# The eight layer normalisations of a two-layer transformer block: VectorE or GpSimd

### What does this kernel compute?

```python
x = x + _L0_xattn_ref(_layernorm(x, axis=-1), ctx_1024, ctx_1024, ...)   # attention with a learned temperature
x = x + _L0_ffn_ref(_layernorm(x, axis=-1), ...)                         # 8 experts, top 2
x = x + _L1_xattn_ref(ctx_1024, _layernorm(x, axis=-1), mask_BxS2_bk0, ...)
x = x + _L1_ffn_ref(_layernorm(x, axis=-1), ...)                         # 32 experts, top 8
```

### Which lines change?

The `norm` step moves from VectorE's program into GpSimd's. The operation is written as `tensor_scalar` with the mean and rstd as scalars of a partition, where it was `scalar_tensor_tensor` with rstd spread as a tensor. The place of the steps in the order and the semaphores are the same.

```diff
+            def norm(b, k):
+                pool.wait_ge(rstd_ready[b], k + 1)
+                if k:
+                    pool.wait_ge(xnT_done[b], k)
+                for t in range(TB):
+                    last = pool.tensor_scalar(xn[b][:, t, :], X[k][:, TB * b + t, :], mv[:, k, TB * b + t, 0:1],
+                                              rstd[:, k, TB * b + t:TB * b + t + 1], ALU.subtract, ALU.mult)
+                last.then_inc(xn_ready[b], 1)
...
-            def norm(b, k):
-                dve.wait_ge(rstd_ready[b], k + 1)
-                if k:
-                    dve.wait_ge(xnT_done[b], k)
-                for t in range(TB):
-                    last = dve.scalar_tensor_tensor(xn[b][:, t, :], X[k][:, TB * b + t, :], mv[:, k, TB * b + t, 0:1],
-                                                    bc(rstd[:, k, TB * b + t:TB * b + t + 1], [P, D]), ALU.subtract, ALU.mult)
-                last.then_inc(xn_ready[b], 1)
```

More of the change, by code:

```diff
@@ L485, in qkv @@
                                    mhalf[:, 0:4 * TB], ALU.pow).then_inc(rs_ready[b], 1)
-            steps = dict(ctx=ctx_step, keys=keys, stats=stats_step, bias=add_bias, split0=split0, mem=mem, chunk=chunk, qkv=qkv)
+            steps = dict(ctx=ctx_step, keys=keys, stats=stats_step, norm=norm, bias=add_bias, split0=split0, mem=mem, chunk=chunk, qkv=qkv)
             schedule(lambda name, *args: steps[name](*args) if name in steps else None)
@@ L1274, in turn1 @@
                 dve.reciprocal(rden[b][:, i:i + 1], den[b][:, i:i + 1]).then_inc(rden_ready[b], 1)
-            steps = dict(stats=stats_step, norm=norm, turned=turned, ctx=ctx_step, vbd=vbd_step, keys=keys, query=query, tile=tile,
+            steps = dict(stats=stats_step, turned=turned, ctx=ctx_step, vbd=vbd_step, keys=keys, query=query, tile=tile,
                          spread=spread, feats=feats_step, mlp=mlp, temp=temp, back=back, proj=proj, low0=low0,
```

### What does the profiler show before the change?

One profiled execution on the slowest core, in us unless ns is written; L12 is line 12 of the kernel. 1 busy time (PEld: TensorE's weight loads), 2 busy tenths in 40 slices (PEclk: granted clock), 3 DMA queues, 4 the chain that ended last, 5 costly groups with the idle time before them and its releaser, 6 DMA issues.

```text
span 379.0 us, 4655 instructions
## 1 busy us (share of the span) xinstructions
PE 309.8 (82%) x1666; PEld 253.8 (67%) x1666; DVE 228.4 (60%) x621; ACT 136.7 (36%) x241; POOL 113.2 (30%) x115
## 2 busy tenths in 40 slices
PE   2747668989659959699779988999889993969996
PEld 1524346779548956598557877888668893647886
DVE  3867776236453378567786555666975544684551
ACT  1846447433136712122542344644433210222220
POOL 8231002000010007450968453010037551005851
PEclk9986855565558858899989999999999998688999
DMA  8303000003200000000000000000000000000000
GB/s 275 148 1 118 0 3 0 0 2 116 120 0 2 0 2 0 0 2 1 1 0 2 0 3 0 2 1 2 0 0 3 1 2 28 0 0 3 0 2 28
DMA packets 4171, 8.17 MB, mean 22 GB/s; under 512 B 652, under 2 KB 2958, under 8 KB 3764
## 3 DMA queue, kind: packets, MB, share of 16 engines
q1 hardware_dynamic: 3588, 7.11, 5.2%
q10 hardware_dynamic: 512, 0.68, 0.7%
q0 software_dynamic: 48, 0.08, 0.1%
HBM read 7.35 MB, written 0.52 MB: 21 GB/s over the span
## 4 chain that ended last, share of the span: by engine, by line
PE 64%; DVE 21%; ACT 6%; issue 6%; DMA 1%; POOL 1%; DVEq 0%; ACTq 0%; POOLq 0%
PE PS L836 12%; PE PS L773 8%; PE PS L810 7%; PE PS L812 6%; PE PS L811 6%; DVE xn L949 3%; PE PS L734 3%; DVE ring L1210 3%; PE PS L897 2%; PE PS L711 2%; PE PS L912 2%; PE PS L761 2%; PE PS L704 2%; ACT sh L546 2%; PE PS L790 2%
## 5 line engine op out<-in xcount | busy, mean ns | idle before, releaser
L479 POOL TENSOR_TENSOR ring<-ring,wt 128x512 f32<-128x512 f32 x56 | 70.8, 1287 | 77.9 <-ACT wt L498 53.3
L1196 DVE SCALAR_TENSOR_TENSOR ring<-th,PS 128x512 f32<-128x512 f32 x58 | 39.6, 685 | 46.4 <-ACT th L610 46.2
L610 ACT ACTIVATE th<-PS 128x512 f32<-128x512 f32 x58 | 34.6, 598 | 82.6 <-PE PS L812 82.3
L810 PE MATMUL PS<-xth,uph 128*128 128x512 f32 x116 | 55.6, 479 | 8.9 <-DVE ring L1210 8.1
L836 PEld LDWEIGHTS PS<-wdn_s,ring 128*128 128x128 f32 x464 | 58.3, 193 | 3.4
L836 PE MATMUL PS<-wdn_s,ring 128*128 128x128 f32 x464 | 58.6, 276 | 0.0
L811 PE MATMUL PS<-xth,upl 128*128 128x512 f32 x116 | 49.3, 425 | 0.0
L812 PE MATMUL PS<-xtl,uph 128*128 128x512 f32 x116 | 48.9, 422 | 0.0
L401 POOL TENSOR_TENSOR rstd<-ve,mhalf 128x4 f32<-128x4 f32 x8 | 8.2, 1028 | 127.8 <-DVE ve L941 127.8
L1210 DVE TENSOR_TENSOR ring<-ring,PS 128x512 f32<-128x512 f32 x56 | 38.1, 681 | 4.7 <-PE PS L812 4.6
L810 PEld LDWEIGHTS PS<-xth,uph 128*128 128x128 f32 x116 | 24.3, 209 | 21.2 <-DVE ring L1210 17.2
(11 more groups left out here) (212 smaller groups left out, 491.8 us busy)
## 6 DMA issues: line engine op xcount, KB each, us to landing
raw<-in_up SPq DMA_DIRECT2D x2, 1088.0 KB, 5.0
raw<-in_up SPq DMA_DIRECT2D x2, 768.0 KB, 7.8
wdn_s<-in_wdn SPq DMA_DIRECT2D x1, 1024.0 KB, 6.9
wdn_s<-in_wdn SPq DMA_DIRECT2D x1, 768.0 KB, 8.7
x<-in_x SPq DMA_DIRECT2D x2, 256.0 KB, 4.0
out_x<-x SPq DMA_DIRECT2D x2, 256.0 KB, 2.2
vec<-in_vecs ACTq DMA_DIRECT2D x1, 313.0 KB, 7.6
wa_s<-in_wa ACTq DMA_DIRECT2D x1, 256.0 KB, 4.2
```

What stands on the lines that cost most here:

```text
L479: pool.tensor_tensor(slot, slot, wt[b][:, :], ALU.mult).then_inc(u_ready[b], 1)
L610: act.activation(th[b][:, i % 2, :], bank(b, i % 2), ACT.Tanh, scale=0.5).then_inc(th_ready[b], 1)
L810: pe.matmul(place, wh, xth[b][:, :], start=True, stop=False)
L1196: dve.scalar_tensor_tensor(ring[b][:, i % RING, :], th[b][:, i % 2, :], 1.0, bank(b, i % 2), ALU.add, ALU.mult).then_inc(hg_ready[b], 1)
```

### How long did it take before?

| | us |
|---|---|
| three runs: median (lowest, highest) | 384.03 (381.39, 385.67) |
| profiled execution: own time; span | 380.79; 379.0 |
| TensorE matmul busy | 309.8 (82%) |
| VectorE busy | 228.4 (60%) |
| ScalarE busy | 136.7 (36%) |
| GpSimd busy | 113.2 (30%) |
| mean granted TensorE clock | 0.847 of full speed |

### What was predicted before the run?

TensorE, running its queue in order and waiting for xn at each norm, was taken to set the pace; -2.5 + 3.3 us, about +0.8, less a few tenths, gave 384.6 us, range 379 to 393.

### Faster or slower?

The edit cost 5.3% of the run time.

The changed kernel takes 403.22 us (median of four runs, 401.80 to 405.78) against 382.84 us before: a ratio of 1.053, 95% interval 1.044 to 1.062. That is 20.4 us slower; the two profiled executions span 379.0 and 401.5 us, 22.5 us apart.

A forecast was written before the change was run, and what follows sets the result against it.

The forecast's parts named there:

- the price of the norm on GpSimd: Four 128x128 operations on GpSimd estimated at 1.1 to 1.6 us, from its 128x512 add at 1.09 us; VectorE took 1.14 us.
- the norms that directly follow the power: Both batches' last norms and batch 0's second: little changes, some tenths of a us each at most.
- The sum: Change over the norms: -2.5 + 3.3, about +0.8 us, with a few tenths back from VectorE time set free.
- The places: Three norms where GpSimd's earlier work decides the start: batch 1's second, batch 0's third and batch 1's third.
- batch 1's second norm: After four ring multiplications on GpSimd, xn ready near 152.5 instead of 155.05 us: 2.5 us won.
- batch 1's third: GpSimd first clears and fills attention tiles; xn ready near 226.2 instead of 222.87 us: 3.3 us lost.
- Batch 0's third norm: Four ring multiplications end near 189.9; xn ready near 191.4 us against 191.56 before: nothing changes.
- The strongest way to slower: GpSimd's norm runs like its contended bias add, 4.46 us; 3.3 us more on seven norms gives about 407 us.
- VectorE's freed time: VectorE time set free by moving the norm gives a few tenths of a us back.

### Why was the prediction wrong?

384.6 us (379 to 393) was forecast, no real change; the kernel took 403.22 us against 382.84 us, a ratio of 1.053 (1.044 to 1.062).

**Main cause.** TensorE, which does its steps in the order of the program and waits for xn at seven of the eight norms, waits longer, because the norm takes longer on GpSimd: four `tensor_scalar` over 128x128 take 3.13 us undisturbed, VectorE's four passes took 1.14 us. Its waits for xn grew from 19.3 to 36.8 us, 17.5 of the 22.5 us between the two profiled executions. Longer norms make 13.0 us of that and later starts 4.7 us. With the old kernel's passes merely made three times on VectorE, in the old place, so that a norm took 3.2 us where nothing disturbed it, the kernel took 401.08 us, 1.050 times the kernel before; with the norm on VectorE but released at GpSimd's place it took 388.77 us, 1.017 times.

**The step that failed** is the price of the norm on GpSimd, the estimate "1.1 to 1.6 us for four". It came from the bias add of 128x512 elements, 1.09 us, as if four operations with scalars of a partition had to be about as fast as one with two tensors. They are not: one `tensor_scalar` over all 128x512 elements took 2.08 us, and split into four it took 3.13 us, which makes 0.35 us for each further operation and 1.73 us for the elements. The estimate missed by 1.5 to 2 us, at seven norms that TensorE waits for. Thus the norms that directly follow the power, said to change by some tenths, lost 2.0 to 2.1 us each (2.19 to 4.29 us from the power's start to xn, at batch 0's second). The sum has no term for batch 0's first norm, which lost 3.0 us. The Trainium skill, "GPSIMD Engine Reference", section "Engine selection", puts one-input work on GpSimd at roughly line rate and two-input work at about half VectorE's speed. On GpSimd here it was the other way round: over 128x512 elements the one-input operation with two scalars took 2.08 us and the two-input add 1.09 us; the measurement decides.

**The places** were read rightly. The forecast laid GpSimd's own work (four ring multiplications, the set-up of the attention tiles, or both) ahead of the norm at three places, and from the old timeline that put its start 6.0, 10.0 and 4.9 us after the power (rstd) began at batch 1's second, batch 0's third and batch 1's third norm. GpSimd began it after 6.02, 9.96 and 4.94 us. So batch 1's second norm did win, but 1.0 us for 2.5, and batch 1's third lost 5.0 us for 3.3: the start was right, the length was not.

**Batch 0's third norm**, forecast as unchanged, lost 4.5 us. Of this 1.6 us is a later start; the rest is a collision that the change itself let in. VectorE has a 3.61-us subtraction of 128x2048 with two SBUF inputs in its queue right behind the norm. While the norm ran on VectorE, the order of that queue kept them apart. On GpSimd the norm starts when it can, the subtraction starts beside it, and the norm took 6.22 us instead of 3.13, with one of its operations at 3.89 us beside the subtraction. With the set-up moved behind the norm, it ran ahead of the subtraction in 3.12 us, and the kernel came down to 390.02 us (1.022 times before).

**The strongest way to slower** named 407 us, near the measured time, for another reason: every norm stretched like a contended bias add (4.46 us). Of the seven norms that TensorE waits for, only batch 0's third was held up that much (6.22 us) and its first a little (3.80 us); the other five take 3.13 or 3.14 us by themselves.

**VectorE's freed time** was to give a few tenths back. Its busy time fell from 228.4 to 214.5 us, but TensorE's waits for VectorE's ring products fell by only 1.0 us (8.1 to 7.1).

**What stays open.** With the set-up behind the norm and one wide operation for four (it used the first tile's mean and rstd for all), TensorE waited 18.4 us for xn, less than before, and the profiled span was 376.8 against 379.0 us. Its three other runs, at a granted clock of 0.833 to 0.840 against 0.855, took 384.93 to 389.07 us, so a small cost of the move besides length and place is neither shown nor excluded. What sets the clock of a run was not tried. The change also rewrote the operation, from `scalar_tensor_tensor` with rstd spread as a tensor to `tensor_scalar` with rstd as a scalar of a partition. The old form was not run on GpSimd, so whether it would be as slow there stays open too. Of the 22.5 us between the profiled executions, some 5 us lie outside the time from the power to xn: 1.5 us ahead of the first norm, where TensorE waited 8.5 us for a load instead of 6.9, and 3.4 us in the stages between the norms.

### What carries over to other kernels?

When an operation changes engines, price it by a row of the same operation with the same kinds of operands on the new engine; if there is none, a row of the same size but another operation is no bound, and the range has to be open to a factor of two or three (here 3.13 us against 1.09). Multiply that price by how often the operation stands alone between two other engines, as here between the power and TensorE. Then ask what the old engine's queue kept apart: its order was also a lock between the moved operation and the ones behind it.

### What did the runs show of the hardware?

GpSimd's `tensor_scalar` with two scalars of a partition, float32: 0.80 us for 128x128, 2.08 us for 128x512; its `tensor_tensor` add for 128x512: 1.09 us.

Beside VectorE's 128x2048 subtraction with two SBUF inputs, a 128x128 `tensor_scalar` of GpSimd that began 0.5 us after it took 3.89 us instead of 0.80. A 128x512 one that had begun 1.05 us before the subtraction took its usual 2.08 us, and the subtraction 3.69 us, against 3.63 us with GpSimd idle.

TensorE's granted clock was not the same in the same stages of the two traces. Stages of the trace before, then after (stretch: length, busy us of TensorE, its weight loads, VectorE, ScalarE and GpSimd, granted clock, DMA share, GB/s): the stage behind batch 1's first norm, and that behind batch 1's third.

```profile
27.21:50.91 23.70, 16.27 (x52) 9.67 (x52) 19.48 (x51) 12.28 (x22) 1.31 (x2) 0.72 0.14 47
...
222.86:253.49 30.63, 28.84 (x192) 24.25 (x193) 17.02 (x40) 16.15 (x43) 5.65 (x6) 1.00 0.00 1
```

```profile
30.65:58.12 27.47, 20.05 (x54) 11.49 (x54) 19.83 (x52) 12.76 (x22) 1.32 (x2) 0.56 0.12 41
...
230.05:238.12 8.07, 2.29 (x16) 1.88 (x14) 1.40 (x3) 1.43 (x4) 7.71 (x14) 0.85 0.02 3
238.12:270.90 32.78, 30.98 (x192) 25.96 (x193) 17.03 (x40) 16.30 (x42) 4.03 (x4) 0.93 0.00 0
```

The first stage ran 3.8 us longer with nearly the same work, at a mean clock of 0.56 instead of 0.72; the last ran 2.2 us longer at 0.93 instead of 1.00, after 8.07 us in which TensorE was busy for 2.29. At other stages the clock was higher than before, and over all stages between the norms 3.4 us were lost. Whether the longer waits caused the lower clock isn't shown. Runs of one and the same kernel differ in their clock too: the kernel before took 379.02 us at a mean clock of 0.860 and 384.48 us at 0.835.
